# Twenty constant products on zeros ahead of batch 0's transposes, the first q, k product begun with the high parts, the weights' low parts ahead of x's statistics

## The chip, the cores and the metric

The kernel runs on one core of a Trainium2 chip. The metric is the device time of one execution in microseconds (us), as a median of several runs. The core has five engines that run on their own and wait for each other by semaphores: PE (TensorE, matrix products and transposes), DVE (VectorE), ACT (ScalarE), POOL (GpSimd) and SP (SyncE, which here issues the transfers). PE works through LDWEIGHTS (shown as PEld) and MATMUL instructions and writes into eight banks of PSUM. A PE product of plain float32 operands stands as two records in the trace, one of the "fp32r" type as one.

## What is computed

One decoder layer on x of 4 batches, 256 tokens, 256 channels, in float32: a linear attention with decay, a cross attention to a context, and a router with eight experts of which two are taken.

```
x = x + attn(layernorm(x))      # q, k, v products, rotary, decayed attention, rms norm, Wo
x = x + xattn(layernorm(x), ctx)
x = x + ffn(layernorm(x))       # top 2 of 8 experts
```

Only the first lines of `attn` matter here:

```
q = (x @ Wq).reshape(B, T, H, D);  k = (x @ Wk)...;  v = (x @ Wv)...
q = _rotary(q);  k = _rotary(k)
```

## The kernel before

All is written by hand: each engine has one list of steps in a fixed order, with waits on semaphores between them (`wait_ge(s, n)`: until step s has been done n times). Nothing reorders a list. A batch is two tiles of 128 tokens. Products that need more precision than the fast type has are split: an operand is a high part (`_hi`, a cast) and a low part (`_lo`, what the cast lost), and `split_product` sums high by high, low by high and high by low, two channel halves each, so six matmuls.

SP issues the loads in one row: batch 0's x, Wq, Wk, Wv, batch 1's x, constants, batch 2's x, the decay table, the context, batch 3's x, and then smaller weights and the experts' weights. ACT issues the load of the identity matrix (`ident`, a part of `cst`).

For batch 0 the start goes as follows. ACT and DVE centre a tile each (`x0_mean` and `x0_shift` on ACT, L544 and L548; `x0_centre` on DVE, L871 and L873), since the scale of the layer norm is put in later. PE transposes the centred x (`x_T(0)`, L1440), ACT casts it to its high part (`x_high`, L541), DVE subtracts to get the low part (`x_low`, L877). The weights go the same way: `w_qkv_high(n)` on ACT (L507), `w_qk_low(n)` on DVE (L842, n = 0 for q and 1 for k), `w_v_low` on POOL (L400). PE then makes `qk_product(0, 1)`, `qk_product(0, 0)` (L1427, tile 1 first) and `v_product(0)`.

DVE also takes the statistics of each batch: `x_stats(b)` (L854, L857, L862: two BN_STATS, two BN_AGGR, the negated mean) and `x_scales(b)` (L865, L867, L868). ACT centres batches 1 to 3 with that mean (`x_centre(b)`, L552) and copies the products out (`qk_out`, L556; `v_out`, L561, which needs a scale of `x_scales`). Then POOL makes the sine part of the rotary step (`rotate_sin`, L410), DVE the cosine part (`rotate_cos`, L885) and the sum (`rotate_add`, L889), and PE transposes q and k (`qk_T`, L1477).

ACT's list around the change, which is in a fixed order too:

```
            x_high(0, 4)
            w_qkv_high(2)
            x_centre(1)
            qk_out(0, 1, 4)
            x_centre(2)
            qk_out(0, 0, 5)
            v_out(0, 1, 4)
            v_out(0, 0, 4)
```

(with its waits left out). `keep_clock(k, n)` makes k products of the identity with itself into bank n, which nobody reads (L1432); `warm_up` is the same. PE's list begins with three of these once the identity has landed, and has five more between batch 0's transposes and the first product, and two ahead of `qk_T(0, 0)`.

Of the kernel before, what the change touches and what calls it, by code (L numbers as in the profile page):

```python
# [14 lines left out]
P = 128  # L15
B, T, D = 4, 256, 256
TILES = T // P
KC = D // P
# [62 lines left out]
def decoder_layer(nc, x, ctx, wq, wk, wv, wo, rms_w, w_k, b_k, ln_gamma, ln_beta, wr, we, be,  # L81
                  consts, decay, out):
    with ExitStack() as stack:
        def sb(name, shape, dt=F32):
            return stack.enter_context(nc.sbuf_tensor(name, shape, dt))

        def two(name, shape, dt=F32):
            return [sb(f"{name}{n}", shape, dt) for n in range(2)]
# [4 lines left out]
        def sem(name):  # L93
            return stack.enter_context(nc.semaphore(name))
# [4 lines left out]
        w_qkv_hi, w_qkv_lo = (sb(f"w_qkv_{n}", [P, KC, 3 * D], F32R) for n in ("hi", "lo"))  # L99
# [12 lines left out]
        nhalf = sb("nhalf", [P, 2])  # L112
        act_warm = sb("act_warm", [P, 2])
        onescol = sb("onescol", [P, 1])
        ident = cst[:, C_IDENT:C_IDENT + P]


# [9 lines left out]
        xT_hi, xT_lo = two("xT_hi", [P, KC, T], F32R), two("xT_lo", [P, KC, T], F32R)  # L127
# [73 lines left out]
        def bank(n):  # L201
            return low[:, n, :] if n < 4 else high[:, n - 4, :]
# [52 lines left out]
        s_qk_product = sem("qk_product_done")  # L255
# [36 lines left out]
        s_w_qk_low = sem("w_qk_low_done")  # L292
        s_w_qkv_high = sem("w_qkv_high_done")
        s_w_r_high = sem("w_r_high_done")
        s_w_v_low = sem("w_v_low_done")
        s_warm = sem("warm_done")
        s_x0_centre = sem("x0_centre_done")
        s_x0_mean = sem("x0_mean_done")
        s_x0_shift = sem("x0_shift_done")
# [10 lines left out]
        s_x_T = sem("x_T_done")  # L310
        s_x_centre = sem("x_centre_done")
        s_x_high = sem("x_high_done")
        s_x_low = sem("x_low_done")
        s_x_scales = sem("x_scales_done")
        s_x_stats = sem("x_stats_done")
# [185 lines left out]
        def _(act):  # L501
# [28 lines left out]
            def ctx_out(n):  # L530
                act.copy(ctxT[:].rearrange("p b n -> p (b n)"), bank(n)).then_inc(s_ctx_out, 1)
# [8 lines left out]
            def x_high(b, n):  # L540
                act.copy(xT_hi[b % 2][:], bank(n).rearrange("p (c n) -> p c n", c=KC)).then_inc(s_x_high, 1)  # L541
# [16 lines left out]
            def v_out(b, t, n):  # L558
                vp = vpad[b % 2][:, t].rearrange("p (k a) n -> p k (a n)", a=2)
                vp = vp.rearrange("p k (u n) -> p k u n", n=DH)[:, :, 0:4:3, :]  # L560
                act.activation(vp, bank(n)[:, t * D:(t + 1) * D].rearrange("p (k a n) -> p k a n", a=2, n=DH),  # L561
                               ACT.Copy, scale=inv1[b][:, t:t + 1]).then_inc(s_v_out, 1)
# [62 lines left out]
            act.wait_ge(s_wqkv[1], 16)  # L625
            w_qkv_high(1)
            act.wait_ge(s_x_T, 1)
            x_high(0, 4)
            act.wait_ge(s_wqkv[2], 16)
            w_qkv_high(2)  # L630
            act.wait_ge(s_x_stats, 2)
# [7 lines left out]
            act.wait_ge(s_v_product, 1)  # L639
            v_out(0, 1, 4)  # L640
            v_out(0, 0, 4)
            act.wait_ge(s_ctx_T, 1)
            ctx_out(5)
            act.wait_ge(s_x_T, 2)
            x_high(1, 6)
            act.wait_ge(s_x_stats, 4)
            x_centre(3)
            act.wait_ge(s_x_T, 3)
# [185 lines left out]
        def _(dve):  # L834
            ve = nc.vector
            own = Steps()

            def after(n):
                dve.wait_ge(s_step, n)

            def w_qk_low(n):
                ve.tensor_tensor(w_qkv_lo[:, :, n * D:(n + 1) * D], w_qkv[:, :, n * D:(n + 1) * D],  # L842
                                 w_qkv_hi[:, :, n * D:(n + 1) * D].bitcast(F32), ALU.subtract).then_inc(s_w_qk_low, 1)
# [8 lines left out]
            def moments(stats, mv, src):  # L852
                for t in range(TILES):
                    ve.bn_stats(stats[:, t, :], src[:, t, :]).then_inc(s_step, own.tick())  # L854
                for t in range(TILES):
                    after(own.n - TILES + 1 if t == 0 else own.n - 1)
                    ve.bn_aggr(mv[:, t, :], stats[:, t, :]).then_inc(s_step, own.tick())  # L857
                after(own.n)

            def x_stats(b):  # L860
                moments(stats1[b % 2], mv1[b % 2], xin[b])
                ve.tensor_scalar(nmean[b][:], mv1[b % 2][:, :, 0], -1.0, None, ALU.mult).then_inc(s_x_stats, 1)  # L862

            def x_scales(b):
                ve.tensor_scalar(var1[b % 2][:], mv1[b % 2][:, :, 1], LN_EPS, None, ALU.add).then_inc(s_step, own.tick())  # L865
                after(own.n)
                ve.reciprocal(inv1[b][:], var1[b % 2][:])  # L867
                ve.tensor_scalar(eps_rms[b][:], var1[b % 2][:], RMS_EPS, None, ALU.mult).then_inc(s_x_scales, 1)  # L868

            def x0_centre():  # L870
                ve.tensor_reduce(x0_total[:], xin[0][:, 0, :], AX_X, ALU.add).then_inc(s_step, own.tick())  # L871
                after(own.n)
                ve.scalar_tensor_tensor(out=xc[0][:, 0, :], in0=x0_total[:].to_broadcast([P, D]), scalar=-1.0 / D,  # L873
                                        in1=xin[0][:, 0, :], op0=ALU.mult, op1=ALU.add).then_inc(s_x0_centre, 1)

            def x_low(b, n):
                ve.tensor_tensor(xT_lo[b % 2][:], bank(n).rearrange("p (c n) -> p c n", c=KC), xT_hi[b % 2][:].bitcast(F32),  # L877
                                 ALU.subtract).then_inc(s_x_low, 1)
# [129 lines left out]
            def unit_one_add(b, e, t, n):  # L1008
                ve.scalar_tensor_tensor(out=acc[b % 2][:, t, :], in0=bank(n)[:, 0:D], scalar=gate_x[b % 2][:, t, e:e + 1],
                                        in1=acc[b % 2][:, t, :], op0=ALU.mult, op1=ALU.add).then_inc(s_unit_one_add, 1)  # L1010

            dve.wait_ge(s_x[0], 16)
            x0_centre()
            dve.wait_ge(s_x0_centre, 1)
            x_stats(0)
            dve.wait_ge(s_w_qkv_high, 1)
            w_qk_low(0)
            dve.wait_ge(s_x_stats, 1)
            x_scales(0)
            dve.wait_ge(s_w_qkv_high, 2)  # L1020
            w_qk_low(1)
            dve.wait_ge(s_x_high, 1)
            x_low(0, 4)
            dve.wait_ge(s_x[1], 16)
            x_stats(1)
            dve.wait_ge(s_x_stats, 2)
# [396 lines left out]
        def _(pe):  # L1423
            def split_product(dst, a_hi, a_lo, b_hi, b_lo, a_cols, b_cols):
                for n, (a, w) in enumerate(((a_hi, b_hi), (a_lo, b_hi), (a_hi, b_lo))):
                    for c in range(KC):
                        mm = pe.matmul(dst, a[:, c, a_cols], w[:, c, b_cols], start=(n == 0 and c == 0), stop=(n == 2 and c == KC - 1))  # L1427
                return mm

            def keep_clock(k, n):  # L1430
                for _ in range(k):
                    pe.matmul(bank(n)[:, 0:P], ident, ident, start=True, stop=True)  # L1432

            def warm_up(k, n):
                keep_clock(k, n)

            def transposes(src, n, done):
                for t in range(TILES):
                    for c in range(KC):
                        mm = pe.transpose(bank(n)[:, c * T + t * P:c * T + (t + 1) * P], src[:, t, c * P:(c + 1) * P], ident)  # L1440
                mm.then_inc(done, 1)
# [4 lines left out]
            def ctx_T(n):  # L1446
                for b in range(B):
                    mm = pe.transpose(bank(n)[:, b * P:(b + 1) * P], cin[:, b].rearrange("p t d -> p (t d)"), ident)
                mm.then_inc(s_ctx_T, 1)
# [12 lines left out]
            def x_T(b, n):  # L1462
                transposes(xc[b % 2], n, s_x_T)

            def qk_product(b, t, n):
                split_product(bank(n), xT_hi[b % 2], xT_lo[b % 2], w_qkv_hi, w_qkv_lo, slice(t * P, (t + 1) * P),
                              slice(0, 2 * D)).then_inc(s_qk_product, 1)

            def v_product(b, n):
                for t in range(TILES):  # L1470
                    mm = split_product(bank(n)[:, t * D:(t + 1) * D], xT_hi[b % 2], xT_lo[b % 2], w_qkv_hi, w_qkv_lo,
                                       slice(t * P, (t + 1) * P), slice(2 * D, 3 * D))
                mm.then_inc(s_v_product, 1)
# [91 lines left out]
            def unit_one(b, e, t, n):  # L1565
                split_product(bank(n)[:, 0:D], h3T_hi[b % 2], h3T_lo[b % 2], w_e_hi, w_e_lo, slice(t * P, (t + 1) * P),
                              slice(e * D, (e + 1) * D)).then_inc(s_unit_one, 1)

            pe.wait_ge(s_ident, 16)
            warm_up(2, 4)  # L1570
            keep_clock(1, 0)
            pe.wait_ge(s_x0_shift, 1)
            pe.wait_ge(s_x0_centre, 1)
            x_T(0, 4)
            keep_clock(5, 0)
            pe.wait_ge(s_x_low, 1)
            qk_product(0, 1, 4)
            qk_product(0, 0, 5)
            pe.wait_ge(s_qk_out, 1)
            pe.wait_ge(s_w_v_low, 1)  # L1580
            v_product(0, 4)
            pe.wait_ge(s_ctx, 16)
            pe.wait_ge(s_qk_out, 2)
            ctx_T(5)
            x_T(1, 6)
            x_T(2, 7)
            pe.wait_ge(s_wx, 32)
            pe.wait_ge(s_v_out, 2)
            w_ctx_T(4)
# [230 lines left out]
```

## Time and profile before

| | us |
|---|---|
| median of 3 runs | 130.19 |
| lowest and highest run | 130.19, 130.44 |
| span of the profiled execution, first to last instruction | 128.2 |
| PE busy | 119.8 (93%) |
| DVE busy | 107.8 (84%) |
| ACT busy | 63.3 (49%) |
| POOL busy | 38.3 (30%) |

The profile shows one execution; its own total is not listed apart from the runs, so its span of 128.2 us stands beside them. Busy shares are averages over the span; in the first 15 us loads are still landing (up to 442 GB/s are moved there), and the engines wait for these and for each other.

### The profile page before, as it was taken

How to read it: one execution, taken by the hardware profiler on the slowest of the kernel's cores; microseconds unless marked ns; L12 is line 12 of the kernel's file. 1: busy time of each engine (PE TensorE's matmuls, PEld its weight loads, DVE VectorE, ACT ScalarE, POOL GpSimd, SP SyncE). 2: the span in 40 equal slices, each digit the busy share in tenths (PEclk: the TensorE clock that was granted, in tenths of full speed). 3: DMA queues.
4: the chain of work that ended last, by engine and by line, in shares of the span. 5: the costliest groups of instructions: out<-in, count | busy, mean ns of one | idle time of the engine just before them, and what ended most of it. 6: DMA issues, size and time to landing. Idle time of an engine off the chain costs nothing.

```text
span 128.2 us, 2760 instructions
## 1 busy us (share of the span) xinstructions
PE 119.8 (93%) x1041; PEld 97.8 (76%) x1041; DVE 107.8 (84%) x319; ACT 63.3 (49%) x185; POOL 38.3 (30%) x50
## 2 busy tenths in 40 slices
PE   0999999999787999999999999999999999999991
PEld 0888886798465678987898767888886888878890
DVE  0796866899975999999799999999986899995992
ACT  4748998955799537535924832054813450001000
POOL 8031523999981215332301006102231102000000
PEclk9999999999999999999999999999999999999999
DMA  3999995000000000000000001010001001010102
GB/s 98 335 380 297 274 360 172 0 0 5 5 0 0 0 5 0 5 0 0 5 0 0 0 0 46 3 41 5 3 0 41 0 0 41 5 43 0 41 0 82
DMA packets 8109, 7.34 MB, mean 57 GB/s; under 512 B 2312, under 2 KB 7968, under 8 KB 7968
## 3 DMA queue, kind: packets, MB, share of 16 engines
q1 hardware_dynamic: 7952, 7.11, 17.4%
q8 instruction: 8, 0.13, 0.4%
q10 hardware_dynamic: 144, 0.07, 0.3%
q14 instruction: 5, 0.04, 0.1%
HBM read 6.12 MB, written 1.05 MB: 56 GB/s over the span
## 4 chain that ended last, share of the span: by engine, by line
PE 71%; POOL 9%; DMA 6%; ACT 5%; DVE 3%; SPq 3%; issue 1%
PE low L1427 26%; PE high L1427 16%; DMA xin<-in_x 6%; POOL w_e_lo L396 5%; PE low L1484 4%; PE high L1440 3%; PE high L1501 3%; PE high L1547 3%; POOL rot_b L410 3%; PE high L1519 2%; PE high L1536 2%; DVE qk L889 2%; PE high L1529 2%; PE low L1477 2%; PE low L1501 1%; PE high L1492 1%
## 5 line engine op out<-in xcount | busy, mean ns | idle before, releaser
L1004 DVE SCALAR_TENSOR_TENSOR acc<-low,gate_x,acc 128x256 f32<-128x256 f32 x42 | 19.5, 479 | 2.2 <-PE low L1427 1.9
L901 DVE TENSOR_TENSOR probs<-low,dec 128x1024 f32<-128x1024 f32 x16 | 19.1, 1218 | 1.8 <-PE low L1484 1.6
L1427 PE MATMUL low<-w_e_hi,h3T_hi 128*128 128x512 f32 (+1 forms) x50 | 15.6, 394 | 0.0
L1427 PE MATMUL low<-w_e_lo,h3T_hi 128*128 128x512 f32 (+1 forms) x50 | 14.8, 376 | 0.0
L1427 PE MATMUL low<-w_e_hi,h3T_lo 128*128 128x512 f32 (+1 forms) x50 | 14.8, 376 | 0.0
L396 POOL TENSOR_TENSOR w_e_lo<-w_e,w_e_hi 128x512 fp32r<-128x512 f32 x8 | 11.0, 1404 | 4.4 <-ACT w_e_hi L520 4.4
L1427 PEld LDWEIGHTS low<-w_e_lo,h3T_hi 128*128 128x128 f32 x50 | 9.1, 188 | 1.9
L1427 PEld LDWEIGHTS low<-w_e_hi,h3T_lo 128*128 128x128 f32 x50 | 9.1, 188 | 1.9
L1484 PE MATMUL low<-qx,kT 32*128 32x256 f32 x128 | 9.2, 400 | 0.6 <-DVE qd L893 0.6
L392 POOL TENSOR_TENSOR x_rs<-x_ve,nhalf 128x2 f32<-128x2 f32 x4 | 2.8, 690 | 22.5 <-DVE x_ve L952 22.5
L1427 PEld LDWEIGHTS low<-w_e_hi,h3T_hi 128*128 128x128 f32 x50 | 8.3, 189 | 1.4 <-issue 0.5
L1427 PE MATMUL high<-w_qkv_hi,xT_hi 128*128 128x512 f32 (+1 forms) x32 | 9.1, 368 | 0.0
L410 POOL TENSOR_TENSOR rot_b<-qk,cst 128x256 f32<-128x256 f32 x8 | 7.0, 889 | 6.5 <-ACT qk L556 6.5
L1004 DVE SCALAR_TENSOR_TENSOR acc<-high,gate_x,acc 128x256 f32<-128x256 f32 x18 | 8.6, 478 | 0.2
L1427 PE MATMUL high<-w_qkv_lo,xT_hi 128*128 128x512 f32 (+1 forms) x32 | 8.2, 339 | 0.0
L1427 PE MATMUL high<-w_qkv_hi,xT_lo 128*128 128x512 f32 (+1 forms) x32 | 8.2, 338 | 0.0
L1484 PEld LDWEIGHTS low<-qx,kT 32*128 32x128 f32 x128 | 5.8, 184 | 3.0 <-issue 1.5
L429 POOL TENSOR_TENSOR x<-x,mean 128x512 f32<-128x512 f32 x4 | 4.2, 1040 | 9.3 <-DVE eps_sim L927 9.3
L1427 PEld LDWEIGHTS high<-w_qkv_hi,xT_hi 128*128 128x128 f32 x32 | 5.4, 196 | 2.0 <-issue 1.0
L1501 PE MATMUL high<-probs,vpad 128*32 128x128 f32 x192 | 6.6, 275 | 0.0
L556 ACT COPY qk<-high 128x512 f32<-128x512 f32 x8 | 4.7, 589 | 3.2 <-PE high L1427 3.1
L1427 PEld LDWEIGHTS high<-w_qkv_hi,xT_lo 128*128 128x128 f32 x32 | 5.5, 190 | 0.8
(174 smaller groups left out, 293.2 us busy)
## 6 DMA issues: line engine op xcount, KB each, us to landing
w_e<-in_L_ffn_We SPq DMA_DIRECT2D x2, 1024.0 KB, 6.6
xin<-in_x SPq DMA_DIRECT2D x4, 256.0 KB, 4.8
dec<-in_decay SPq DMA_DIRECT2D x1, 1024.0 KB, 7.1
out<-acc SPq DMA_DIRECT2D x8, 128.0 KB, 1.7
w_qkv<-in_L_attn_Wq SPq DMA_DIRECT2D x1, 256.0 KB, 3.4
w_qkv<-in_L_attn_Wk SPq DMA_DIRECT2D x1, 256.0 KB, 3.7
w_qkv<-in_L_attn_Wv SPq DMA_DIRECT2D x1, 256.0 KB, 4.3
cin<-in_ctx SPq DMA_DIRECT2D x1, 256.0 KB, 7.7
```

What stands on the lines that cost most here:

```text
L392: gp.tensor_tensor(dst[:], src[:], nhalf[:], ALU.pow).then_inc(done, 1)
L396: gp.tensor_tensor(w_e_lo[:, c, cols], w_e[:, c, cols], w_e_hi[:, c, cols].bitcast(F32), ALU.subtract).then_inc(s_w_e_low, 1)
L410: o = gp.tensor_tensor(rot_b[b % 2][:, :, :, a, :], v[:, :, :, 1 - a, 0:ROT], sin[:, :, a, :].unsqueeze(2).to_broadcast([P, TILES, 2 * H, ...
L429: gp.tensor_tensor(x1[b % 2][:], x1[b % 2][:], mean3[b % 2][:].unsqueeze(2).to_broadcast([P, TILES, D]), ALU.subtract).then_inc(s_x1_centr ...
L556: act.copy(qk[b % 2][:, t, :], bank(n)).then_inc(s_qk_out, 1)
L901: ve.tensor_tensor(probs[:, t, i, :], low[:, 2 * i:2 * i + 2, :].rearrange("p a n -> p (a n)"), dec[:, i, :], ALU.mult).then_inc(s_scores_ ...
L1004: ve.scalar_tensor_tensor(out=acc[b % 2][:, t, :], in0=bank(n)[:, (e % 2) * D:(e % 2 + 1) * D], scalar=gate_x[b % 2][:, t, e:e + 1], in1=a ...
L1427: mm = pe.matmul(dst, a[:, c, a_cols], w[:, c, b_cols], start=(n == 0 and c == 0), stop=(n == 2 and c == KC - 1))
L1440: mm = pe.transpose(bank(n)[:, c * T + t * P:c * T + (t + 1) * P], src[:, t, c * P:(c + 1) * P], ident)
L1484: mm = pe.matmul(low[:, r, g * 2 * P:(g + 1) * 2 * P], kT[b % 2][rows, t, g, :], qx[b % 2][rows, t, g, :, :], start=True, stop=True)
L1501: mm = pe.matmul(at[32 * q:32 * q + 32, t, g, :], vpad[b % 2][:, t, g * 8 + q * 2 + par, :], pr[:, t, q // 2, q % 2, g, par, :], start=(pa ...
L1547: mm = pe.matmul(bank(n)[:, t * 2 * E:(t * 2 + 2 - k) * E], h[b % 2][:, c, t * P:(t + 1) * P], w, start=(k == 0 and c == 0), stop=(k == 1 ...
```

## The change

A tile `busy` of 128x128 zeros is new; DVE clears it as its first instruction. `keep_clock` multiplies that tile with itself instead of the identity, so PE needs no load for it. PE begins with twenty such products in place of three, ahead of batch 0's transposes, and has six in place of five behind them. Batch 0's transposes go into bank 5 in place of 4. The first q, k product (`first_qk_product`) is written out: it waits for x's high part for its first pair of matmuls, for the weights' low parts for the second, and for x's low part for the third. On DVE the two `w_qk_low` and `x_low(0)` go ahead of `x_stats(0)` and `x_scales(0)`. Lastly batch 1's and 2's transposes go ahead of the context's on PE, with waits of their own, and `x_high(1)` goes ahead of `ctx_out` on ACT.

```diff
+        busy = sb("busy", [P, P])
@@ ACT
-            x_high(0, 4)
+            x_high(0, 5)
...
+            act.wait_ge(s_x_T, 2)
+            x_high(1, 6)
             act.wait_ge(s_ctx_T, 1)
             ctx_out(5)
-            act.wait_ge(s_x_T, 2)
-            x_high(1, 6)
@@ DVE
+            ve.memset(busy[:], 0.0).then_inc(s_busy, 1)
             dve.wait_ge(s_x[0], 16)
             x0_centre()
...
@@ PE
             def keep_clock(k, n):
                 for _ in range(k):
-                    pe.matmul(bank(n)[:, 0:P], ident, ident, start=True, stop=True)
+                    pe.matmul(bank(n)[:, 0:P], busy[:], busy[:], start=True, stop=True)
+            def first_qk_product(t, n):
+                cols = slice(t * P, (t + 1) * P)
+                pe.wait_ge(s_x_high, 1)
+                for c in range(KC):
+                    pe.matmul(bank(n), xT_hi[0][:, c, cols], w_qkv_hi[:, c, 0:2 * D], start=(c == 0), stop=False)
+                pe.wait_ge(s_w_qk_low, 2)
+                for c in range(KC):
+                    pe.matmul(bank(n), xT_hi[0][:, c, cols], w_qkv_lo[:, c, 0:2 * D], start=False, stop=False)
+                pe.wait_ge(s_x_low, 1)
+                for c in range(KC):
+                    mm = pe.matmul(bank(n), xT_lo[0][:, c, cols], w_qkv_hi[:, c, 0:2 * D], start=False, stop=(c == KC - 1))
+                mm.then_inc(s_qk_product, 1)
...
+            pe.wait_ge(s_busy, 1)
+            keep_clock(20, 0)
             pe.wait_ge(s_ident, 16)
-            warm_up(2, 4)
-            keep_clock(1, 0)
             pe.wait_ge(s_x0_shift, 1)
             pe.wait_ge(s_x0_centre, 1)
-            x_T(0, 4)
-            keep_clock(5, 0)
-            pe.wait_ge(s_x_low, 1)
-            qk_product(0, 1, 4)
+            x_T(0, 5)
+            keep_clock(6, 0)
+            first_qk_product(1, 4)
             qk_product(0, 0, 5)
             pe.wait_ge(s_qk_out, 1)
             pe.wait_ge(s_w_v_low, 1)
             v_product(0, 4)
+            pe.wait_ge(s_x_centre, 1)
+            x_T(1, 6)
+            pe.wait_ge(s_x_centre, 2)
+            x_T(2, 7)
             pe.wait_ge(s_ctx, 16)
             pe.wait_ge(s_qk_out, 2)
             ctx_T(5)
-            x_T(1, 6)
-            x_T(2, 7)
```

How PE's list begins before, up to the products of batch 0's first tiles (`cst` is the identity, `xc` the centred x, `low` and `high` are the banks 0 to 3 and 4 to 7, one row stands for one product):

```order
L1432 MATMUL high<-cst 128x128 x2
L1432 MATMUL low<-cst 128x128
L1440 MATMUL high<-cst,xc 128x128 x4
L1432 MATMUL low<-cst 128x128 x5
L1427 MATMUL high<-w_qkv_hi,xT_hi 128x512 x2
L1427 MATMUL high<-w_qkv_hi,xT_lo 128x512 x2
L1427 MATMUL high<-w_qkv_lo,xT_hi 128x512 x2
```

And the same place on PE now (line numbers are those of the changed file):

```order
L1435 MATMUL low<-busy 128x128 x20
L1453 MATMUL high<-cst,xc 128x128 x4
L1435 MATMUL low<-busy 128x128 x6
L1441 MATMUL high<-w_qkv_hi,xT_hi 128x512 x2
L1444 MATMUL high<-w_qkv_lo,xT_hi 128x512 x2
L1447 MATMUL high<-w_qkv_hi,xT_lo 128x512 x2
```

Twenty products now stand ahead of batch 0's four transposes in place of three, and the low part of x is needed by the last pair of the first product in place of the second.

DVE's list before, from the centring of batch 0's first tile (L871, L873) to the start of batch 1's statistics:

```order
L871 TENSOR_REDUCE x_total<-xin 128x1
L873 SCALAR_TENSOR_TENSOR xc<-x_total,xin 128x256
L854 BN_STATS stats_0<-xin 128x6 x2
L857 BN_AGGR mv_0<-stats_0 128x2 x2
L862 TENSOR_SCALAR nmean<-mv_0 128x2
L842 TENSOR_TENSOR w_qkv_lo<-w_qkv,w_qkv_hi 128x2x256
L865 TENSOR_SCALAR var_0<-mv_0 128x2
L867 RECIPROCAL inv_0<-var_0 128x2
L868 TENSOR_SCALAR eps_rms<-var_0 128x2
L842 TENSOR_TENSOR w_qkv_lo<-w_qkv,w_qkv_hi 128x2x256
L877 TENSOR_TENSOR xT_lo<-high,xT_hi 128x512
L854 BN_STATS stats_1<-xin 128x6 x2
```

And the same place on DVE now:

```order
L1014 MEMSET busy 128x128
L873 TENSOR_REDUCE x_total<-xin 128x1
L875 SCALAR_TENSOR_TENSOR xc<-x_total,xin 128x256
L844 TENSOR_TENSOR w_qkv_lo<-w_qkv,w_qkv_hi 128x2x256 x2
L879 TENSOR_TENSOR xT_lo<-high,xT_hi 128x512
L856 BN_STATS stats_0<-xin 128x6 x2
L859 BN_AGGR mv_0<-stats_0 128x2 x2
L864 TENSOR_SCALAR nmean<-mv_0 128x2
L867 TENSOR_SCALAR var_0<-mv_0 128x2
L869 RECIPROCAL inv_0<-var_0 128x2
L870 TENSOR_SCALAR eps_rms<-var_0 128x2
L856 BN_STATS stats_1<-xin 128x6 x2
```

Batch 0's statistics and scales now stand between `x_low(0)` (xT_lo) and batch 1's statistics, where before they stood ahead of `x_low(0)`.

## Rows read from the trace of the kernel before

**Rows 1.** The page: PE's busy time, and its granted clock in 40 slices.

```profile
PE 119.8 (93%) x1041; PEld 97.8 (76%) x1041; DVE 107.8 (84%) x319; ACT 63.3 (49%) x185; POOL 38.3 (30%) x50
...
PEclk9999999999999999999999999999999999999999
```

**Rows 2.** The chain that ended last, in order of time: start, us, what.

```profile
5.25 8.19 DMA xin<-in_x
...
13.46 0.75 DVE stats L854 x2
...
14.54 0.70 DVE qk L889
...
15.29 1.09 PE low L1477 x8
...
21.39 2.57 POOL w_e_lo L396 x2
```

**Rows 3.** Timeline of PE: start, us, line, operation, tiles, records in one row.

```profile
3.42 1.22 PE L1432 MATMUL high<-cst 128*128 128x128 f32 x4 [3.42 <-DMA cst<-in_consts]
4.43 0.63 PE L1432 MATMUL low<-cst 128*128 128x128 f32 x2
5.13 1.12 PE L1440 MATMUL high<-cst,xc 128*128 128x128 f32 x4
6.04 2.34 PE L1432 MATMUL low<-cst 128*128 128x128 f32 x10
8.24 1.05 PE L1427 MATMUL high<-w_qkv_hi,xT_hi 128*128 128x512 f32 x2
9.13 0.63 PE L1427 MATMUL high<-w_qkv_hi,xT_lo 128*128 128x512 f32 x2
9.59 0.63 PE L1427 MATMUL high<-w_qkv_lo,xT_hi 128*128 128x512 f32 x2
...
14.49 0.71 PE L1432 MATMUL low<-cst 128*128 128x128 f32 x4
...
37.68 0.66 PE L1440 MATMUL high<-cst,x 128*128 128x128 f32 x4
```

**Rows 4.** Timeline of DVE, 6.9 to 13 us.

```profile
6.90 0.69 DVE L842 TENSOR_TENSOR w_qkv_lo<-w_qkv,w_qkv_hi 128x512 fp32r<-128x512 f32 x1
7.50 0.69 DVE L877 TENSOR_TENSOR xT_lo<-high,xT_hi 128x512 fp32r<-128x512 f32 x1
8.10 0.74 DVE L854 BATCH_NORM_STATS2 stats<-xin 128x6 f32<-128x256 f32 x2
...
9.64 0.74 DVE L854 BATCH_NORM_STATS2 stats<-xin 128x6 f32<-128x256 f32 x2
...
10.64 0.17 DVE L862 TENSOR_SCALAR nmean<-mv 128x2 f32<-128x2 f32 x1
...
12.28 0.69 DVE L885 TENSOR_TENSOR rot_a<-qk,cst 128x512 f32<-128x512 f32 x1 [1.00 <-ACT qk L556]
```

**Rows 5.** Timeline of POOL and ACT, 0 to 14 us.

```profile
0.73 0.31 POOL L382 MEMSET b_e<- 128x256 f32 x1 [0.29 <-POOLq L1808]
...
4.57 0.51 ACT L548 ACTIVATE xc<-xin,x_nmean 128x256 f32<-128x256 f32 x1
...
6.29 0.59 ACT L541 CAST xT_hi<-high 128x512 fp32r<-128x512 f32 x1 [0.18 <-PE high L1440]
...
9.30 0.91 ACT L552 ACTIVATE xc<-xin,nmean 128x256 f32<-128x256 f32 x2 [1.91 <-DVE nmean L862]
...
10.85 0.91 ACT L552 ACTIVATE xc<-xin,nmean 128x256 f32<-128x256 f32 x2
...
11.66 0.59 ACT L556 COPY qk<-high 128x512 f32<-128x512 f32 x1
...
12.33 1.70 POOL L410 TENSOR_TENSOR rot_b<-qk,cst 128x256 f32<-128x256 f32 x2 [3.58 <-ACT qk L556]
```

**Rows 6.** PE's waits from 15 us on, the longest: total, times, longest.

```profile
PE high L1477 <- DVE qk L889: 0.9, 1, 0.9
```

More of the change, by code:

```diff
@@ L296, in decoder_layer @@
         s_warm = sem("warm_done")
+        s_busy = sem("busy_filled")
         s_x0_centre = sem("x0_centre_done")
@@ L1010, in unit_one_add @@
                                         in1=acc[b % 2][:, t, :], op0=ALU.mult, op1=ALU.add).then_inc(s_unit_one_add, 1)
+            ve.memset(busy[:], 0.0).then_inc(s_busy, 1)
             dve.wait_ge(s_x[0], 16)
             x0_centre()
-            dve.wait_ge(s_x0_centre, 1)
-            x_stats(0)
             dve.wait_ge(s_w_qkv_high, 1)
             w_qk_low(0)
-            dve.wait_ge(s_x_stats, 1)
-            x_scales(0)
             dve.wait_ge(s_w_qkv_high, 2)
@@ L1022, in _ @@
             dve.wait_ge(s_x_high, 1)
-            x_low(0, 4)
+            x_low(0, 5)
+            dve.wait_ge(s_x0_centre, 1)
+            x_stats(0)
+            dve.wait_ge(s_x_stats, 1)
+            x_scales(0)
             dve.wait_ge(s_x[1], 16)
@@ L1431, in keep_clock @@
                 for _ in range(k):
-                    pe.matmul(bank(n)[:, 0:P], ident, ident, start=True, stop=True)
-            def warm_up(k, n):
-                keep_clock(k, n)
+                    pe.matmul(bank(n)[:, 0:P], busy[:], busy[:], start=True, stop=True)
[11 more added lines that the diff above has]
+                mm.then_inc(s_qk_product, 1)
             def transposes(src, n, done):
```

## The prediction

> **What bounds the kernel now.** I read the page first. PE is busy 93% of a span of 128.2 us [rows 1], so a change in the first 15 us is worth what it does to the moment from which PE hardly waits any more. The chain that ended last, in order of time, gives that moment [rows 2]. It does not go through PE's first products at all. It goes through the load of batch 3's x, which lands at 13.44, then DVE's statistics of that batch, then the rotary sum of batch 0 (L889, `rotate_add(0)`) at 14.54, and then PE's transposes of q and k at 15.29. `rotate_add(0)` stands behind `x_stats(3)` on DVE, so it waits for that load. Its true input, POOL's `rotate_sin(0)` (L410), starts at 12.33 and takes 1.70, so it is there at 14.03 [rows 5]. The front of the kernel thus has a slack of 0.47 us (14.54 less 14.03 and 0.04 of handing over): being earlier gains nothing, being later than that costs.
>
> From 15.29 on each engine hands to the next: PE's transposes of q and k, its products of batches 1 and 2, ACT's cast of the expert weights, and POOL's low parts of these from 21.39 [rows 2]. After that PE's longest wait is 0.9 us, for another rotary sum at the end of the same POOL row of work [rows 6]. So a shift of `rotate_add(0)` finds no other work to hide in and I carry it to the end one to one.
>
> What sets `rotate_sin(0)`? Going back: it needs `qk_out(0, 0)` on ACT, which starts at 11.66, the moment at which `x_centre(2)` (from 10.85) leaves ACT [rows 5]; that one needs batch 2's mean, which DVE writes at 10.64 to 10.81 [rows 4]. DVE works without a pause from x's low parts (`x_low(0)`, 7.50 to 8.19) through `x_stats(1)`, `x_scales(1)` and `x_stats(2)` up to there. So from the end of `x_low(0)` to the end of `rotate_sin(0)` there are 5.84 us (14.03 less 8.19), and they hang on DVE and ACT, not on the products.
>
> **The change part by part.** *Twenty constant products.* They start when DVE has cleared the tile. The engines' own work starts at 0.73, where POOL's memset of twice the elements takes 0.31 [rows 5]; I put PE's start at 1.0. A constant product is two records on PE. Five products, ten records, and a short wait lie between 6.04 and 8.24, so one costs at most 0.44; I take 0.43. At 14.49 four records take 0.71 with the drain of the last, where at 3.42 they took 1.22; I put the product at half the price there, 0.22 [rows 3]. The page prints the granted clock as full in every slice [rows 1], but the same form says otherwise: the first two products of 512 columns start 0.89 before the next pair, and the next pair 0.46 before the one after [rows 3]. PE ran at the lower of its two levels (1.2 GHz) until about 9.1, 5.7 us after its first product at 3.42, and at the upper one (2.4 GHz) afterwards.
>
> So twenty products cost 4.4 us if PE were at the upper level from the start and 8.6 if it stayed at the lower one. How soon it rises under these products no row shows; the bounds are at once and never. The nearest row is the 5.7 us of before, in which PE had two gaps and a mixture of work; the new stretch is unbroken, so I take somewhat less, 4.6 us, a choice. Then 10.3 products run in the first 4.6 us (0.15 goes to the first one's start), the other 9.7 take 2.1, and the last is out at 7.7. The transposes of batch 0 stand behind them on PE's queue. Today they start at 5.13, when ACT's shift (from 4.57, 0.51) is done. They will run at the upper level, 0.66 instead of 1.12 [rows 3], and be done at 8.4 instead of 6.25. `x_high(0)` takes 0.59 [rows 5] and 0.04 ahead of it: 9.0. `x_low(0)` takes 0.69 and 0.04: 9.75, against 8.19 today. First term: **+1.56**.
>
> The Trainium skill, "TensorE: Matmul & The Clock Gate", Part 1, says that the moment of the rise is not tied to a kernel's start and differs from run to run of the same kernel. No run here shows it. By that the first term is a spread and not a number: two runs of the new kernel could differ by some tenths, where those of before differ by 0.25.
>
> *Weights' low parts ahead of x's statistics.* `w_qk_low(0)` and `(1)` now go ahead of `x_stats(0)` and `x_scales(0)`, and these stand behind `x_low(0)`. In before `x_low(0)` waited for no high part of x (6.88) but for the second `w_qk_low`, 6.90 to 7.59 [rows 4]; the move is free for it. But 1.54 us of DVE's work (from the start of `x_stats(1)` at 8.10 to that of `x_stats(2)` at 9.64, a whole batch of statistics and scales [rows 4]) leaves a place where DVE will now be idle, waiting for late transposes, and enters the row of work of 5.84 us that ends in `rotate_sin(0)`. `x_centre(1)` and `x_centre(2)` stand ahead of `qk_out(0, 1)` and `qk_out(0, 0)` on ACT, so what delays the statistics of batches 1 and 2 delays both. Second term: **+1.54**.
>
> *First product begun with the high parts.* It no longer waits for `x_low(0)` but for `x_high(0)`, and takes its third pair after the low parts. With six fillers (1.3 us) behind the transposes it starts at 9.4 and ends at 11.0, the second at 12.5. But ACT takes them only after the centring: `qk_out(0, 1)` at 9.75 + 1.54 + 2.02 (10.21 less 8.19) = 13.3 and `qk_out(0, 0)` at 9.75 + 1.54 + 3.47 (11.66 less 8.19) = 14.8. The products then have 2.3 us to spare, so this edit, and the sixth filler, count nothing; their cover is those two centrings, and without it they would be worth at most the 0.46 of one pair.
>
> *The rest.* The memset falls in DVE's idle time before 3.97. Bank 5 for x's transposes lets the first product start in bank 4; the second, in bank 5, comes after `x_low(0)` anyway. Batch 1's and 2's transposes ahead of the context's, and `x_high(1)` ahead of `ctx_out`, trade places with work of 0.6 us in a stretch whose end waits for `rotate_add(0)`: nothing, and at most the few tenths that PE waits there today. New on PE: the wait for `x_centre` 1 and 2 ahead of these transposes. Behind it stand the context's transposes and those of q and k; both centrings are done by 14.8, before the products of v are.
>
> *Sum.* `x_low(0)` ends at 9.75, `rotate_sin(0)` 1.54 + 5.84 later, at 17.13. `x_stats(3)` no longer waits for its load (13.44), and follows the cosine part that starts with `rotate_sin(0)`; 0.69 and 1.1 us later it is through, at about the same 17.1. `rotate_add(0)` goes at 17.17 instead of 14.54: 1.56 + 1.54 - 0.47 = **+2.63**. The span would be 130.8. The three runs of before lie 2.0 to 2.2 above the span of the profiled execution; I leave that as it is and put the sum on the median: 130.19 + 2.6 = **132.8 us**.
>
> **The rivals.** *PE is at the upper level almost at once.* Then the twenty products end at 5.55, the transposes at 6.2, `x_low(0)` at 7.6, 0.6 earlier than today. The moved statistics still cost 1.54, so -0.6 + 1.54 - 0.47 = +0.5: 130.7. Against it: 5.7 us at the lower level in before.
>
> *Not slower: the load of batch 3 hides it all.* DVE stands idle for 1.0 us before the cosine part and 0.5 before `x_stats(3)`; if the rise comes early and ACT finds the centrings done in time, the moved 1.54 us falls into these 1.5 and `rotate_add(0)` stays at 14.54: 130.2, and with the new order of the transposes perhaps 0.4 less, 129.8. It decides from `x_low(0)` at 7.1 or earlier, which needs the last constant product by 5.1. For it speaks that the load's landing doesn't move; against it that twenty products need 4.4 us even at the upper level, from 1.0. The Trainium skill, "TensorE: Matmul & The Clock Gate", "Why this matters for your kernels", advises to keep PE busy without a break so that it gets to the upper level early. By that rule the first pairs and the transposes would save 0.9 us. In this kernel the load takes that gain away, by rows 2, so the rule leads to this rival and not past it.
>
> *PE stays low, or falls again.* If zeros don't raise the clock, the products end at 9.75, the transposes (1.12) at 10.9, `x_low(0)` at 12.2: +4.0 + 1.54 - 0.47, 135.3. Or the new wait of PE between the second q, k product (12.5) and `v_product(0)` (13.9, after `qk_out(0, 1)`) sends it back to the lower level, and the transposes of q and k (1.09) and what follows cost 1 to 2 us more: 134 to 135. Against: after the wait of 0.9 us in before the transposes at 37.68 ran at the upper level [rows 3, 6].
>
> **How the numbers follow.** The forecast, a delay of 1.0 to 3.8 us with a rise 2 to 6.5 us after PE's start, has a chance of 0.66; an early rise with up to 1.0 us lost 0.11; hidden by the load or a little faster 0.14, of which 0.07 are faster by over 0.2%; low or falling clock 0.09. A difference of 0.2%, 0.26 us, is about what a measurement of this kernel can tell from no change. That gives faster 0.07, same 0.08, slower 0.85. The range takes in most of the early rise and the lower half of the last rival: 130.8 to 134.2.
>
> **What would show it.** Right: in the profile after, the constant products run from about 1 us to well past 5.1, at two prices, batch 0's transposes start near 7.7, DVE is idle ahead of `x_low(0)`, ACT's `qk_out(0, 0)` follows `x_centre(2)` without a gap, and `rotate_add(0)` follows POOL's L410 with `x_stats(3)` done before; the chain's first part has DVE's statistics instead of the load of x. From there to the end the time is that of before. Wrong: transposes at 5.1 to 5.6, or `rotate_add(0)` near 14.5, or a later wait on PE that is shorter than before by as much as the front was late.

## The result and the profile after

The changed kernel takes 132.64 us (median of 4 runs, 132.51 to 133.00), the kernel before 130.19. The ratio is 1.0193, with a 95% interval of 1.0157 to 1.0228: slower, though the interval leaves open whether by as much as 2%. Ratios in this document leave out slow runs, those over 1.5% above the fastest of their kernel; that is one run in all, e1's of 132.93 us. The profiled execution has a span of 130.8 us against 128.2, so the loss lies inside the span.

PE's timeline of the changed kernel answers to [rows 3] (start, us, line, operation, tiles, records):

```profile
1.05 6.87 PE L1435 MATMUL low<-busy 128*128 128x128 f32 x40 [1.05 <-DVE busy L1014]
7.76 0.60 PE L1453 MATMUL high<-cst,xc 128*128 128x128 f32 x4
8.20 1.50 PE L1435 MATMUL low<-busy 128*128 128x128 f32 x12
9.45 0.71 PE L1441 MATMUL high<-w_qkv_hi,xT_hi 128*128 128x512 f32 x2
...
11.86 0.63 PE L1430 MATMUL high<-w_qkv_lo,xT_hi 128*128 128x512 f32 x2
13.90 0.50 PE L1430 MATMUL high<-w_qkv_hi,xT_hi 128*128 128x256 f32 x2 [1.41 <-ACT qk L558]
```

The forty records are the twenty products. Batch 0's transposes follow them at 7.76, where they stood at 5.13, though the centred tile has been there since about 5.0. The first q, k product comes 1.2 us later than before, and then PE waits for ACT to take it out.

DVE's timeline of the changed kernel answers to [rows 4]:

```profile
7.15 0.69 DVE L844 TENSOR_TENSOR w_qkv_lo<-w_qkv,w_qkv_hi 128x512 fp32r<-128x512 f32 x1 [0.89 <-ACT w_qkv_hi L509]
9.01 0.69 DVE L879 TENSOR_TENSOR xT_lo<-high,xT_hi 128x512 fp32r<-128x512 f32 x1 [1.18 <-ACT xT_hi L543]
9.62 0.74 DVE L856 BATCH_NORM_STATS2 stats<-xin 128x6 f32<-128x256 f32 x2
...
10.62 0.28 DVE L864 TENSOR_SCALAR nmean<-mv 128x2 f32<-128x2 f32 x1
...
11.27 0.75 DVE L856 BATCH_NORM_STATS2 stats<-xin 128x6 f32<-128x256 f32 x2
...
13.81 0.17 DVE L864 TENSOR_SCALAR nmean<-mv 128x2 f32<-128x2 f32 x1
...
17.20 0.69 DVE L891 TENSOR_TENSOR qk<-rot_a,rot_b 128x512 f32<-128x512 f32 x1
```

ACT's timeline of the changed kernel, around the second copy of the products, answers to [rows 5]:

```profile
14.01 0.91 ACT L554 ACTIVATE xc<-xin,nmean 128x256 f32<-128x256 f32 x2 [0.17 <-DVE nmean L864]
14.83 0.56 ACT L558 COPY qk<-high 128x512 f32<-128x512 f32 x1
```

And POOL's, with the low part of Wv and the sine part:

```profile
9.58 1.29 POOL L402 TENSOR_TENSOR w_qkv_lo<-w_qkv,w_qkv_hi 128x512 fp32r<-128x512 f32 x1 [6.15 <-ACT w_qkv_hi L509]
15.47 1.70 POOL L412 TENSOR_TENSOR rot_b<-qk,cst 128x256 f32<-128x256 f32 x2 [4.60 <-ACT qk L558]
```

Read them backwards from the rotary sum at 17.20, where it was 14.54. POOL's sine part ends at 17.17. It waited for `qk_out(0, 0)` at 14.83, which came straight behind `x_centre(2)`, which waited for batch 2's mean of 13.81. In between DVE never stops, back to `x_low(0)` at 9.01, ahead of which it stood idle for 1.18 us. So one row of work runs from the constant products to the rotary sum, and the chain of the changed kernel shows it without any load (start, us, what):

```profile
1.05 6.87 PE low L1435 x40
7.92 0.45 PE high L1453 x4
8.39 0.59 ACT xT_hi L543
9.01 0.69 DVE xT_lo L879
9.71 0.66 DVE stats L856 x2
...
14.01 0.91 ACT xc L554 x2
14.92 0.48 ACT qk L558
...
15.47 1.71 POOL rot_b L412 x2
17.20 0.70 DVE qk L891
17.95 1.09 PE low L1490 x8
...
24.04 2.57 POOL w_e_lo L398 x2
```

From there on it is the old chain: POOL's expert weights at 24.04 instead of 21.39, 2.65 later [rows 2], as the rotary sum is 2.66 later and the span 2.6 longer. PE's longest later wait is unchanged [rows 6]; the new one is that of 1.41 us:

```profile
PE high L1430 <- ACT qk L558: 1.4, 1, 1.4
...
PE high L1490 <- DVE qk L891: 0.9, 1, 0.9
```

### The profile page after: what moved, and what is told of

Same layout as the page of the kernel before. It is cut to its first block, busy times and chain, and to the rows that moved or that the text cites. A ratio compares the mean times of both kernels' runs of the same rounds, so it can differ in the third digit from the quotient of the medians.

```text
span 130.8 us, 2833 instructions
## 1 busy us (share of the span) xinstructions
PE 123.4 (94%) x1077; PEld 101.5 (78%) x1077; DVE 108.3 (83%) x320; ACT 63.4 (48%) x185; POOL 38.4 (29%) x50
## 3 DMA queue, kind: packets, MB, share of 16 engines
HBM read 6.12 MB, written 1.05 MB: 55 GB/s over the span
## 4 chain that ended last, share of the span: by engine, by line
PE 75%; POOL 10%; DVE 6%; ACT 6%; issue 1%
PE low L1430 25%; PE high L1430 16%; PE low L1435 5%; POOL w_e_lo L398 5%; PE low L1497 4%; POOL rot_b L412 4%; PE high L1453 3%; PE high L1514 3%; PE high L1560 3%; PE high L1532 2%; PE high L1549 2%; DVE qk L891 2%; PE high L1542 2%; PE low L1490 2%; DVE stats L856 1%; PE low L1514 1%
## 5 line engine op out<-in xcount | busy, mean ns | idle before, releaser
L1435 PE MATMUL low<-busy 128*128 128x128 f32 x56 | 9.1, 333 | 1.1 <-DVE busy L1014 1.1
L1430 PE MATMUL high<-w_qkv_hi,xT_hi 128*128 128x256 f32 (+1 forms) x30 | 8.2, 354 | 1.4 <-ACT qk L558 1.4
L1435 PEld LDWEIGHTS low<-busy 128*128 128x128 f32 x56 | 8.6, 245 | 1.1 <-DVE busy L1014 1.1
L1430 PE MATMUL high<-w_qkv_lo,xT_hi 128*128 128x256 f32 (+1 forms) x30 | 7.6, 335 | 0.0
L1430 PEld LDWEIGHTS high<-w_qkv_hi,xT_hi 128*128 128x128 f32 x30 | 4.8, 188 | 3.6 <-ACT qk L558 2.2
L1430 PE MATMUL high<-w_qkv_hi,xT_lo 128*128 128x256 f32 (+1 forms) x30 | 7.6, 334 | 0.0
```

The lines of the kernel that those rows point to most:

```text
L1435: pe.matmul(bank(n)[:, 0:P], busy[:], busy[:], start=True, stop=True)
```

## The experiments

Two theories stood against the sum of two terms: that the products alone cost the time, and that DVE's new order alone does. A third question was the floor, batch 3's load. The kernel before was run again beside the experiments: 130.14 us beside e1 to e4, and 130.15 us beside e5 to e7, which ran on another chip.

**e1: eight products in place of twenty.**

```diff
-            keep_clock(20, 0)
+            keep_clock(8, 0)
```

> The changed kernel with 8 constant products ahead of batch 0's transposes in place of 20; all else as changed. Both terms (late transposes +1.56, moved statistics +1.54, slack -0.47): the eight products end by 4.7 us, the transposes start near 5.1 again, x_low(0) ends at 8.0 to 8.5, and 1.54 us of statistics stand behind it: rotate_add(0) at 15.4 to 15.9, 131.3 us. If the products alone cost the time: 130.2. If the order of DVE's statistics alone costs it: 132.6, as changed.

Measured: 130.78 to 132.93 us in six runs, ratio 1.0128 (1.0089 to 1.0167). The median, 132.1, hides two groups: two runs of 130.8 with a granted clock of 1.00 and 0.997, and four of 132.1 to 132.9 with 0.987. The profiled run is of the first group. Its timeline of PE:

```profile
5.18 1.09 PE L1453 MATMUL high<-cst,xc 128*128 128x128 f32 x4 [0.35 <-ACT xc L550]
...
9.95 0.63 PE L1430 MATMUL high<-w_qkv_lo,xT_hi 128*128 128x512 f32 x2
12.13 0.51 PE L1430 MATMUL high<-w_qkv_hi,xT_hi 128*128 128x256 f32 x2 [1.55 <-ACT qk L558]
```

And of DVE:

```profile
7.36 0.68 DVE L879 TENSOR_TENSOR xT_lo<-high,xT_hi 128x512 fp32r<-128x512 f32 x1
...
15.43 0.69 DVE L891 TENSOR_TENSOR qk<-rot_a,rot_b 128x512 f32<-128x512 f32 x1
```

`x_low(0)` ends at 8.04, earlier than before the change, and the rotary sum still comes at 15.43, 0.9 late. The products were not all of it. The four of the upper group were not foreseen; e5 takes them up.

**e2: DVE's order of before, with the twenty products.**

```diff
             x0_centre()
+            dve.wait_ge(s_x0_centre, 1)
+            x_stats(0)
             dve.wait_ge(s_w_qkv_high, 1)
             w_qk_low(0)
+            dve.wait_ge(s_x_stats, 1)
+            x_scales(0)
             dve.wait_ge(s_w_qkv_high, 2)
             w_qk_low(1)
             dve.wait_ge(s_x_high, 1)
             x_low(0, 5)
-            dve.wait_ge(s_x0_centre, 1)
-            x_stats(0)
-            dve.wait_ge(s_x_stats, 1)
-            x_scales(0)
```

> The changed kernel with DVE's order of before: x_stats(0) and x_scales(0) ahead of and between the two w_qk_low; 20 products as changed. Both terms: x_low(0) still ends near 9.7, rotate_sin(0) 5.84 us later, rotate_add(0) at 15.6: 131.3 us. If the products alone cost the time: 132.6. If the order alone costs it: 130.2.

Measured: 131.07 us (130.32 to 131.76, ten runs), ratio 1.0066 (1.0040 to 1.0092). So the order alone wasn't the loss either. PE's transposes of batch 0 and DVE in the profiled run, 131.49 us:

```profile
8.15 0.60 PE L1453 MATMUL high<-cst,xc 128*128 128x128 f32 x4
...
9.40 0.69 DVE L879 TENSOR_TENSOR xT_lo<-high,xT_hi 128x512 fp32r<-128x512 f32 x1 [1.76 <-ACT xT_hi L543]
...
16.05 0.69 DVE L891 TENSOR_TENSOR qk<-rot_a,rot_b 128x512 f32<-128x512 f32 x1
```

From the end of `x_low(0)` (10.09) to the rotary sum there are 5.96 us here; in the changed kernel there were 7.50 (17.20 less 9.70). The difference, 1.54, is the moved batch of statistics. The same twenty products let the transposes go at 8.15 here and at 7.76 in the changed kernel: their records start 0.21 us apart until about 6.4 here and until about 5.5 there, and 0.11 apart afterwards. The ten runs spread over 1.4 us; that fits a rise of PE's clock that comes at a different moment in each run, with this term on the path, but only the profiled run shows its moment.

**e3: both undone.** Eight products and DVE's order of before; the rest of the change stays.

> The changed kernel with 8 products and DVE's order of before; first product begun with the high parts, zeros, banks and the order of the later transposes as changed. Both terms: nothing is left of the loss, and the load of batch 3 holds rotate_add(0) at 14.5 whatever the front gained: 130.2 us, within 0.3. If an earlier clock and the earlier start of the first product are worth something once the twenty products are gone: 129.5 or less.

Measured: 130.20 us (129.81 to 130.55, twelve runs), ratio 1.0005 (0.9992 to 1.0017): no difference. The loss is gone, and with it the question of what the other edits are worth by themselves. PE's second q, k product starts at 8.89 here, where it was 10.06 before the change, so PE's front did become faster by more than 1 us; `x_low(0)` did not (it ends at 8.27, before at 8.19). DVE shows why the kernel didn't become faster:

```profile
12.34 0.69 DVE L887 TENSOR_TENSOR rot_a<-qk,cst 128x512 f32<-128x512 f32 x1 [0.98 <-ACT qk L558]
13.69 0.75 DVE L856 BATCH_NORM_STATS2 stats<-xin 128x6 f32<-128x256 f32 x2 [0.65 <-DMA xin<-in_x]
...
14.77 0.69 DVE L891 TENSOR_TENSOR qk<-rot_a,rot_b 128x512 f32<-128x512 f32 x1
```

`x_stats(3)` waits for its load, and the rotary sum stands behind it, as in [rows 2]. And POOL's sine part (12.38 to 14.08 here) was no earlier than before, since `qk_out(0, 0)` waits for `x_centre(2)` and not for the product.

**e4: forty products.**

```diff
-            keep_clock(20, 0)
+            keep_clock(40, 0)
```

> The changed kernel with 40 constant products in place of 20. If the products stand on the path one to one and the added twenty run at the upper level of the clock, 0.22 us each: 4.4 us more than the changed kernel, 137.0 us. If later slack takes up part of a late front: clearly less, 135 or below. If PE were at the lower level during them: 141.

Measured: 137.66 us (137.38 to 138.91, four runs of which three lie below 137.8), ratio 1.0598 (1.0554 to 1.0641), 5.0 us over the changed kernel. The front moved one to one into the end:

```profile
1.05 11.99 PE L1435 MATMUL low<-busy 128*128 128x128 f32 x80 [1.05 <-DVE busy L1014]
12.88 0.60 PE L1453 MATMUL high<-cst,xc 128*128 128x128 f32 x4
```

The transposes are 5.12 us later than in the changed kernel, and the end 5.0 (medians) or 5.1 (spans). That is 0.6 to 0.7 more than twenty products at 0.22. The lower pace of 0.43 a product lasted to about 6.9 us in this run, to about 5.5 in the changed kernel's, so about three more products ran at the lower level.

**e5: e1 with seven more products in the wait.**

```diff
             qk_product(0, 0, 5)
+            keep_clock(7, 0)
             pe.wait_ge(s_qk_out, 1)
```

> e1 (eight products) with seven more constant products behind the second q, k product, where PE waits 1.55 us for qk_out(0, 1). If e1's slower runs (132.1 to 132.9, granted clock 0.987) come from PE's clock falling back after that wait: all runs like e1's undisturbed ones, 130.8 us, granted clock 0.997 or more. If the wait and the clock have nothing to do with each other: the same spread as e1, median 132.1.

Measured: 130.80 us (130.39 to 131.01, ten runs), ratio 1.0044 (1.0028 to 1.0060), granted clock 0.999 or 1.00 in all ten. With seven products that nobody reads, in a stretch where PE stood idle, e1's upper group is gone. The row in question:

```profile
10.29 1.72 PE L1435 MATMUL low<-busy 128*128 128x128 f32 x14
12.14 0.50 PE L1430 MATMUL high<-w_qkv_hi,xT_hi 128*128 128x256 f32 x2
```

This came out as expected if the clock falls after the wait of 1.55 us in e1. It is not shown outright: where the clock fell in those four runs was not seen, since none of them was profiled, and e1 was not run again on e5's chip. They are 1.3 to 2.1 us over the other two. e5 also gives the price of DVE's order when nothing else disturbs: 130.80 less e3's 130.20, 0.6 us. It is less than 1.54 because `x_low(0)` ends earlier in e1's rows than in e3 (8.04 against 8.27) and because in e3 the load holds the rotary sum 0.65 us beyond POOL's sine part: 1.54 less 0.23 less 0.65 is 0.66.

**e6: the kernel before, with batch 3's statistics and centring later.** On DVE `x_stats(3)` and `x_scales(3)` go behind `state_mask(0)`, on ACT `x_centre(3)` goes behind `b_e_high`, and the two fillers ahead of `qk_T(0, 0)` are gone.

```diff
-            dve.wait_ge(s_x[3], 16)
-            x_stats(3)
             dve.wait_ge(s_rotate_sin, 1)
             dve.wait_ge(s_rotate_cos, 1)
             rotate_add(0)
...
             state_mask(0, 5)
+            dve.wait_ge(s_x[3], 16)
+            x_stats(3)
```

> The kernel before with x_stats(3), x_scales(3) and x_centre(3) moved behind batch 0's rotary sum and the work after it, and without the two filler products ahead of the q, k transposes. If the load of batch 3's x holds rotate_add(0) by 0.47 us: rotate_add(0) at 14.1, 0.45 us faster than before, 129.7. If that load binds nothing: 130.1.

Measured: 129.54 us (129.26 to 129.90, seven runs) beside 130.15 for the kernel before, ratio 0.9949 (0.9930 to 0.9968). The floor is real: the rotary sum now follows POOL.

```profile
14.21 0.69 DVE L889 TENSOR_TENSOR qk<-rot_a,rot_b 128x512 f32<-128x512 f32 x1 [1.09 <-POOL rot_b L410]
14.82 1.29 DVE L877 TENSOR_TENSOR xT_lo<-high,xT_hi 128x512 fp32r<-128x512 f32 x2
```

The gain is 0.61 by the medians and not 0.45. In the profiled runs the rotary sum is 0.33 earlier (14.21 against 14.54; `x_low(0)` ended at 8.36, 0.17 later than before) and POOL's expert weights, at 20.94, are 0.45 earlier. So something is gained behind the rotary sum too: `x_low(1)` starts at 14.82 instead of 15.88, since `x_scales(3)` no longer stands ahead of it. That this is the reason was not tested by itself, and neither was the removal of the fillers.

**e7: a faster version.** e3 with e6's moves, and with the two rows of work untangled that e2 and e3 showed:

```diff
-            x_centre(1)
             qk_out(0, 1, 4)
+            x_centre(1)
-            x_centre(2)
             qk_out(0, 0, 5)
+            x_centre(2)
...
-            w_ctx_T(4)
-            keep_clock(2, 2)
             qk_T(0, 0, 0)
             qk_T(0, 1, 0)
+            w_ctx_T(4)
```

(waits move with their steps).

> e3 with batch 3's statistics and centring late as in e6, qk_out(0, 1) and qk_out(0, 0) on ACT ahead of x_centre(1) and x_centre(2), and the w_ctx transpose behind the q, k transposes, without the two fillers there. If only these rows of work hold the rotary sum and the rest follows it one to one: qk_out(0, 0) at 10.5, rotate_add(0) at 12.9, 1.5 to 1.9 us faster than before, 128.5. If other loads or PE's work take over as the bound (context, w_ctx, expert weights): half of that or less, 129.4 or above.

Measured: 128.78 us (128.62 to 128.92, five runs), ratio to the kernel before 0.9889 (0.9869 to 0.9908). It beats both kernels, but by less than the 1.5 to 1.9 us that were expected if the rest followed one to one. Its chain (start, us, what):

```profile
1.74 4.34 DMA w_qkv<-in_L_attn_Wk
...
6.11 0.62 ACT w_qkv_hi L509
6.72 0.50 ACT xT_hi L543
...
7.26 0.74 PE high L1441 x2
...
10.47 0.60 ACT qk L558
...
11.13 1.72 POOL rot_b L412 x2
...
12.87 0.70 DVE qk L891
```

`qk_out(0, 0)` starts at 10.47 and the rotary sum at 12.87, 1.67 before [rows 2]. 1.37 us reach the end. POOL's expert weights come at 20.00, 1.39 earlier; most of the rest is lost where `w_ctx_T` now stands between the transposes of q and k (13.62) and PE's next products (14.84): 1.22 from one to the other, 0.93 in the kernel before (15.29 to 16.22). The first link is now the load of Wk, and the first product, begun with the high parts, lies on the path, which it does in none of the other chains. What it and the early clock are worth there was not measured, as no run has e7's lists without them.

## Why the prediction was right, and where its steps missed

**The bound was read right.** The rotary sum of batch 0, and not PE's first products, sets the front. e3 (PE's products faster by 1 us, end unchanged) and e6 (statistics moved, end faster) show both sides of it.

**First term, late transposes: +1.56 predicted, +1.51 measured** (`x_low(0)` ends at 9.70 against 8.19). The twenty products start at 1.05 (taken as 1.0), run at two prices, and let the transposes go at 7.76 (predicted 7.7). The point of the rise was a choice between two far bounds, 4.6 us after PE's start; in the profiled run it was some 4.5, in e2's 5.3 and in e4's 5.9, under the same products from the same start. That the choice came so near is luck in part: in e2's run the transposes went 0.39 later for it. The sentence from "TensorE: Matmul & The Clock Gate" in the Trainium skill, that the rise isn't tied to the kernel's start, agrees with these three runs.

**Second term, moved statistics: +1.54 predicted, +1.65 measured** in the changed kernel (9.62 to 11.27), 1.54 in e1 (7.96 to 9.50), and 1.54 between e2 and the changed kernel. The 0.11 is one instruction, the negated mean of batch 0, which took 0.28 instead of 0.17; more of it below. The step said that the move of `w_qk_low` was free. It was, but with less cover than written: the second one started at 7.15 (before: 6.90), because Wk landed later in this run and ACT waited 0.96 us for it. The late transposes hid that.

**The slack, -0.47: right in the sum** (14.54 against 14.07). As a gain it was mis-sized in the expectation of e6, 0.61 measured for 0.45; e6's rows show some of it behind the rotary sum.

**The first product and its fillers: nothing, as predicted.** It ended before ACT was free; PE waited 1.41 us (1.4 predicted) for `qk_out(0, 1)`.

**One to one to the end:** 2.66 at the rotary sum, 2.65 at POOL's expert weights, 2.6 in the span; e4 the same with 5.12 and 5.0.

**The rivals.** "At the upper level almost at once" fell: the lower pace lasted to about 5.5. "Not slower" fell with the result: the last constant product was out at about 7.8, where this rival needed 5.1. Even with them at their old place, in e5, the new order costs 0.6 us. "PE stays low" fell, zeros raise the clock as the identity did. "PE falls again" did not come in the changed kernel's four runs. In e1 a lower clock came in four of six, at 1.3 to 2.1 us for a price of 1 to 2; e5 speaks for its place, the wait for `qk_out(0, 1)`, without showing it. The expectation of e1, 131.3, missed it and lies between its two groups.

## What to carry to other kernels

Before work is put in front of a step to warm an engine, price that work at the cold rate and ask when the step itself is ready: here twenty products of 0.43 and 0.22 us stood 2.7 us longer on PE's queue than the tile needed. When a strict list of steps is reordered to bring one step forward, ask which later step in another list stood behind the one that moved back; here the statistics of one batch held the copies of another batch's products. And a faster front is worth nothing while a load holds the step in which the front ends; first move that load's consumer away, as e6 and e7 do.

## What was not expected of the hardware

In four of e1's six runs PE's clock was lower (granted clock 0.987, 1.3 to 2.1 us lost). e1's profiled run, which is not one of the four, has a wait of 1.55 us on PE, after PE had been busy, with one gap of 0.35 us, since 1.05; no later wait of PE there is longer than 0.9. In the changed kernel a wait of 1.41 us left the clock at 1.00 in all four runs. What tells e1's runs apart was not settled; with the wait filled, in e5, all ten runs stood at 0.999 or 1.00.

The 0.28 us of the negated mean ends at 10.90, and POOL's low part of Wv (L402, 9.58 to 10.87) had just ended. In e2 the same instruction, of batch 1 this time, takes 0.28 from 11.01 to 11.29, and L402 ends at 11.27:

```profile
11.01 0.28 DVE L864 TENSOR_SCALAR nmean<-mv 128x2 f32<-128x2 f32 x1
```

The kernel before has a longer case: the last scale of batch 3, elsewhere 0.15, ends at 15.96, and POOL's product at L416 (15.32, 0.62) ends at 15.94.

```profile
15.43 0.53 DVE L868 TENSOR_SCALAR eps_rms<-var 128x2 f32<-128x2 f32 x1
```

In all three a DVE instruction of two columns ended just behind POOL's, as if held until that was through, while the BN_STATS beside POOL's L402 took no longer than elsewhere (0.74). The Trainium skill, "SBUF — State Buffer", "Who interferes with whom", says that a port pair shared by DVE and GpSimd is locked for a whole instruction, and that some forms of DVE instructions need it and others don't. These three rows agree with it, to within 0.03 us.
